# Six consecutive rows of a batch in one partition, and the second layer's slots filled in the middle norm

## The diff under test

In f0, n1 and f1 partition p now holds rows 6p to 6p + 5 of a batch; the row numbers, the transposes of the sums (f0) and the copy of the transposed norm (n1) are reordered to fit. The fill gives each partition one run of consecutive slots, and a tile of 384 slots is read with 3 consecutive slots in a partition. The fill of the second layer's slots moves from tok to the norm stage, behind its loads on SyncE's queue, with its own memset and iota on GpSimd; the norm stage has 8 buffers instead of 4.

```diff
--- before.py
+++ after.py
@@ -162,7 +162,7 @@
         ident = m.sb("ident", [128, 128])
         consts, spare = m.sb("consts", [T, 2, NT]), m.sb("spare", [T, 1])
         x = m.sb("x", [C_IN, B, L])
-        empty = m.sb("empty", [128, slots[-1].shape[0] // 128, D + 1])
+        empty = m.sb("empty", [128, slots.shape[0] // 128, D + 1])
         ypad = m.sb("ypad", [D, 2, L + 2])
         conv, act = m.sb("conv", [D, 2, L]), m.sb("act", [D, 2, L])
         xt, h0 = m.sb("xt", [T, 2, NT, D]), m.sb("h0", [T, 3, NT, D])
@@ -198,9 +198,7 @@
             for b in range(2, B):
                 sp.dma_start(x[:, b], a["x"][b]).then_inc(x_loaded[b], 16)
             sp.wait_ge(empty_made, 2)
-            for s in slots:
-                n = s.shape[0] // 128
-                sp.dma_start(s.rearrange("(s p) c -> p s c", p=128), empty[:, 0:n]).then_inc(filled, 16)
+            sp.dma_start(slots.rearrange("(p s) c -> p s c", p=128), empty[:]).then_inc(filled, 16)
             for b in range(B):
                 sp.wait_ge(res_ready, b + 1)
                 sp.dma_start(res0_s[b].rearrange("(k p) c -> p k c", p=T), res[:, b % 2]).then_inc(res_stored[b % 2], 16)
@@ -208,7 +206,7 @@
                 sp.dma_start(xln_s[2 * b], fwd[:, b % 2]).then_inc(fwd_stored[b % 2], 16)
                 sp.wait_ge(bwd_ready, b + 1)
                 sp.dma_start(xln_s[2 * b + 1], bwd[:, b % 2]).then_inc(bwd_stored[b % 2], 16)
-            sp.wait_ge(filled, 16 * len(slots))
+            sp.wait_ge(filled, 16)
             for s in range(2):
                 sp.wait_ge(res_stored[s], 16 * B // 2)
                 sp.wait_ge(fwd_stored[s], 16 * B // 2)
@@ -974,9 +972,9 @@
             run(dve, turn)
 
 
-def stage_norm(nc, a, stage, h_in, added, xT_s, res_s):
-
-    S = 4
+def stage_norm(nc, a, stage, h_in, added, xT_s, res_s, slots):
+
+    S = B
     with ExitStack() as ctx:
         m = Mem(nc, ctx, stage)
         ident = m.sb("ident", [128, 128])
@@ -985,16 +983,19 @@
         xn, xT = m.sb("xn", [T, 2, NT, D]), m.sb("xT", [D, S, L])
         stats, mv = m.sb("stats", [T, 2, NT, 6]), m.sb("mv", [T, 2, NT, 2])
         var_eps, rstd = m.sb("var_eps", [T, 2, NT]), m.sb("rstd", [T, 2, NT])
+        empty = m.sb("empty", [128, slots.shape[0] // 128, D + 1])
         pb = [m.ps(f"pb{s}") for s in range(2)]
 
         ident_made, consts_set, dve_step = m.sem("ident_made"), m.sem("consts_set"), m.sem("dve_step")
         loaded = [m.sem(f"loaded{s}") for s in range(S)]
         h_ready, var_ready, rstd_ready, xn_ready = m.sem("h_ready"), m.sem("var_ready"), m.sem("rstd_ready"), m.sem("xn_ready")
+        empty_made, filled = m.sem("empty_made"), m.sem("filled")
         turned, xT_ready = m.sem("turned"), m.sem("xT_ready")
         stored = [m.sem(f"stored{s}") for s in range(S)]
 
         def tiles(ap):
-            return ap.rearrange("(k p) c -> p k c", p=T)
+
+            return ap.rearrange("(p k) c -> p k c", p=T)
 
         block = m.block()
 
@@ -1006,6 +1007,9 @@
                     sp.wait_ge(xn_ready, b - S + 1)
                 sp.dma_start(h[:, b % S], tiles(h_in[b])).then_inc(loaded[b % S], 16)
                 sp.dma_start(y[:, b % S], tiles(added[b])).then_inc(loaded[b % S], 16)
+            sp.wait_ge(empty_made, 2)
+            sp.dma_start(slots.rearrange("(p s) c -> p s c", p=128), empty[:]).then_inc(filled, 16)
+            sp.wait_ge(filled, 16)
 
         @block.tensor
         def _(pe):
@@ -1026,7 +1030,8 @@
                 act.wait_ge(turned, b + 1)
                 if b >= S:
                     act.wait_ge(stored[b % S], 32 * (b // S))
-                nc.scalar.activation(split(xT[:, b % S]), halves(pb[b % 2]), ACT.Copy).then_inc(xT_ready, 1)
+                nc.scalar.activation(xT[:, b % S].rearrange("d (p a k) -> d a k p", a=2, k=3),
+                                     pb[b % 2][:, :, 0:3 * T].rearrange("d a (k p) -> d a k p", k=3), ACT.Copy).then_inc(xT_ready, 1)
                 act.wait_ge(xT_ready, b + 1)
                 act.dma_start(xT_s[b], xT[:, b % S]).then_inc(stored[b % S], 16)
             for s in range(S):
@@ -1055,6 +1060,10 @@
         @block.gpsimd
         def _(pool):
             make_identity(nc, pool, ident, ident_made)
+            nc.gpsimd.memset(empty[:], 0.0).then_inc(empty_made, 1)
+            pool.wait_ge(empty_made, 1)
+            nc.gpsimd.iota(empty[:, :, D].bitcast(mybir.dt.int32), pattern=[[128, empty.shape[1]]], base=2 * B * L,
+                           channel_multiplier=1).then_inc(empty_made, 1)
             pool.wait_ge(consts_set, 1)
             for b in range(B):
                 pool.wait_ge(var_ready, b + 1)
@@ -1206,7 +1216,7 @@
             def load_xg(i):
                 if i >= NX:
                     sp.wait_ge(y_put[i % 3], 16 * G * ((i - NX) // 3 + 1))
-                sp.dma_start(xg[:, i % NX], xs_s[i * P:(i + 1) * P].rearrange("(g p) c -> p g c", p=128)).then_inc(xg_loaded[i % NX], 16)
+                sp.dma_start(xg[:, i % NX], xs_s[i * P:(i + 1) * P].rearrange("(p g) c -> p g c", p=128)).then_inc(xg_loaded[i % NX], 16)
 
             sp.wait_ge(bias_stored, 16)
             for s in range(2):
@@ -1243,7 +1253,7 @@
                     pe.wait_ge(turned_ready, b - 1)
                 for k in range(NT):
                     last = nc.tensor.transpose(pa[b % 2][0:T, k // 3, (k % 3) * D:(k % 3 + 1) * D],
-                                               sums[:, b % 2, k * T:(k + 1) * T], ident[:])
+                                               sums[:, b % 2].rearrange("d (p k) -> d k p", k=NT)[:, k], ident[:])
                 last.then_inc(turn_done, 1)
 
             def turn_back(b):
@@ -1471,8 +1481,8 @@
             pool.sem_inc(mats_made, 1)
 
             def name_rows(r, b):
-                nc.gpsimd.iota(xn[:, b, :, D].bitcast(I32), pattern=[[T, NT]], base=r * B * L + b * L,
-                               channel_multiplier=1).then_inc(ids_made, 1)
+                nc.gpsimd.iota(xn[:, b, :, D].bitcast(I32), pattern=[[1, NT]], base=r * B * L + b * L,
+                               channel_multiplier=NT).then_inc(ids_made, 1)
 
             for b in range(B):
                 name_rows(0, b)
@@ -2300,11 +2310,11 @@
 
 
 def stages(nc, a, out, xln, mix, brow, xT, h, xn, xs, ys, wsc, pool_sems):
-    stage_tok(nc, a, xln, h[0], xs)
+    stage_tok(nc, a, xln, h[0], xs[0])
     stage_mamba(nc, a, xln, brow, mix)
     stage_moe(nc, a, "f0", 1, h[0], xs[0], ys, wsc[0], pool_sems[0:B + 3], mixed=mix, res_s=h[1])
     rows_of_y = ys[0:B * L].rearrange("(b l) c -> b l c", b=B)
-    stage_norm(nc, a, "n1", h[1], rows_of_y, xT[1], h[3])
+    stage_norm(nc, a, "n1", h[1], rows_of_y, xT[1], h[3], xs[1])
     stage_attn(nc, a, xT[1], h[3], h[4])
     stage_moe(nc, a, "f1", 2, h[4], xs[1], ys, wsc[1], pool_sems[B + 3:], affine=(a["f1_ln_g"], a["f1_ln_b"]), out=out)
 
```

## The computation

```python
h = tok(x)                                     # (8, 750, 128), ends in a layer norm
h = h + mamba_both_ways(layernorm(h))
h = h + moe_top1(layernorm(h))                 # 8 experts, 128 -> 512 -> 128
h = h + attention(layernorm(h))
h = h + moe_top2(layernorm(h))
# an MoE: logits = h @ Wr; choose 1 or 2 experts of 8 for each row;
# y = gelu(h @ W1[e] + b1[e]) @ W2[e] + b2[e], times the gate for top 2
```

## The kernel as it stood

| | |
|---|---|
| time before, median of 3 runs | 4149.32 us (4132.36 to 4157.0) |
| the profiled execution, its own time | 4137.41 us |
| its span in the profile | 4135.7 us |
| busy share PE / DVE / ACT / POOL | 73% / 67% / 53% / 71% |
| mean granted TensorE clock | 0.851 |
| DMA over the span | 287872 packets, 381.05 MB, mean 92 GB/s |
| of them under 512 B / under 2 KB | 29975 / 250133 |
| fill of the slots, 7546.5 KB and 4450.5 KB, issue to landing | 75.7 us and 30.0 us |
| mb_bb<-brow, 750 KB in rows of 3000 B, issue to landing | 5.6 us (median) |
| norm stage, first load issued / first issue of the next stage | 2117.33 us / 2221.98 us |
| the last stage's first load / end of the span | 3517.30 us / 4135.7 us |

### Profiler output for the unedited kernel

The page is one execution under the profiler, slowest core; times in us unless marked ns, Lnnn a source line. Parts: engine busy times, 40 slices in busy tenths (PEclk is TensorE's granted clock), DMA queues, the critical chain, the costliest instruction groups (busy, mean ns, idle before and its releaser), DMA issues. The chain is left out here.

```text
span 4135.7 us, 56117 instructions
## 1 busy us (share of the span) xinstructions
PE 3008.5 (73%) x13196; PEld 2085.9 (50%) x13196; DVE 2785.9 (67%) x5666; ACT 2171.8 (53%) x4363; POOL 2926.0 (71%) x3129
## 2 busy tenths in 40 slices
PE   4288888988888888631823899999999998303880
PEld 2134444444444444331821688888888897203770
DVE  4288888888888988661731677778778786512662
ACT  3355555555555555360611677778768776502650
POOL 5389898988888988775423779779779775465550
PEclk7589999999998999855965899999999999556995
DMA  9344444443444443362632011111111110423763
GB/s 148 102 123 107 104 107 101 102 102 96 98 100 109 106 104 97 89 203 75 227 116 81 23 27 28 35 27 25 35 28 30 28 31 20 152 68 101 237 202 91
DMA packets 287872, 381.05 MB, mean 92 GB/s; under 512 B 29975, under 2 KB 250133, under 8 KB 277541
## 3 DMA queue, kind: packets, MB, share of 16 engines
q1 hardware_dynamic: 237180, 312.13, 29.8%
q10 hardware_dynamic: 32872, 43.67, 3.1%
q0 software_dynamic: 17472, 21.66, 1.7%
HBM read 269.85 MB, written 82.86 MB: 85 GB/s over the span
## 5 line engine op out<-in xcount | busy, mean ns | idle before, releaser
L879 POOL TENSOR_TENSOR mb_dbu<-mb_du,mb_bb 128x375 f32<-128x375 f32 x1024 | 942.1, 942 | 134.7 <-DVE mb_du L918 70.1
L830 ACT ACTIVATE mb_da<-mb_dt,mb_a_neg 128x375 f32<-128x375 f32 x1024 | 558.3, 569 | 339.8 <-DVE mb_hs L965 297.8
L2213 POOL TENSOR_TENSOR at_pr<-at_pr,at_gs 125x750 f32<-125x750 f32 x384 | 551.9, 1437 | 30.1
L720 PE MATMUL mb_py<-mb_hcd,mb_ident 128*128 128x375 f32 x1152 | 530.5, 547 | 29.3 <-DVE mb_hcd L957 29.1
L2119 DVE TENSOR_TENSOR at_plo<-at_pt,at_phi 125x375 fp32r<-125x375 f32 x768 | 385.2, 543 | 167.3 <-ACT at_phi L2022 155.0
L965 DVE TENSOR_TENSOR_SCAN mb_hs<-mb_da,mb_hs,mb_dbu 128x375 f32<-128x375 f32 x512 | 487.4, 983 | 13.2 <-ACT mb_da L830 9.7
L965 DVE TENSOR_TENSOR_SCAN mb_hs<-mb_da,mb_dbu 128x375 f32<-128x375 f32 x512 | 455.1, 923 | 58.3 <-ACT mb_da L830 28.2
L865 POOL TENSOR_TENSOR mb_hcp<-mb_hs,mb_cc 128x375 f32<-128x375 f32 x448 | 424.6, 948 | 88.6 <-DVE mb_hs L965 82.5
L2022 ACT ACTIVATE at_phi<-at_pt 125x375 fp32r<-125x375 f32 x768 | 331.6, 483 | 146.7 <-PE at_pt L1927 136.5
L2138 DVE TENSOR_REDUCE at_nm<-at_sc 125x1 f32<-125x750 f32 x384 | 356.5, 928 | 55.5 <-PE at_sc L1915 55.3
L957 DVE TENSOR_TENSOR mb_hcd<-mb_hs,mb_cb 128x375 f32<-128x375 f32 x576 | 301.4, 525 | 127.9 <-PE mb_cb L703 125.0
(11 more groups left out here) (238 smaller groups left out, 6187.7 us busy)
## 6 DMA issues: line engine op xcount, KB each, us to landing
mb_bb<-brow SPq DMA_DIRECT2D x128, 750.0 KB, 5.6
f_wb<-wsc SPq DMA_DIRECT2D x62, 1028.0 KB, 5.3
mb_cc<-brow SPq DMA_DIRECT2D x224, 187.5 KB, 3.3
wsc<-f_ws ACTq DMA_DIRECT2D x16, 1024.0 KB, 6.3
at_khh<-at_khh SPq DMA_DIRECT2D x64, 187.5 KB, 2.5
at_kll<-at_kll SPq DMA_DIRECT2D x64, 187.5 KB, 2.9
f_xg<-xs SPq DMA_DIRECT2D x62, 193.5 KB, 5.5
f_wf<-in_f_W ACTq DMA_DIRECT2D x32, 256.0 KB, 5.8
```

Source lines behind the costliest of these rows:

```text
L720: nc.tensor.matmul(py[:, c, 0:H], ident[:], (hcp if by_pool(n) else hcd)[:, x % 4], start=False, stop=(at_j % (UNITS // 2) >= UNITS // 2 - ...
L830: nc.scalar.activation(da[:, j % DA, 0:H], dt[:, d, c, k * H:(k + 1) * H], ACT.Exp, scale=a_neg[:, d, c, n:n + 1]).then_inc(da_ready, 1)
L879: nc.gpsimd.tensor_tensor(dbu[:, j % 4], du[:, d, c, k * H:(k + 1) * H], bb[:, g % 4, n % BN], ALU.mult).then_inc(dbu_ready, 1)
L2213: nc.gpsimd.tensor_tensor(pr[:, u % 3], pr[:, u % 3], gs[:, c:c + 1].to_broadcast([T, L]), ALU.mult).then_inc(scaled, 1)
```

## A guess before measuring

The prediction took DMA, not an engine, to set the pace where the change acts; savings of 25 + 15 + 10 + 6 + 24 = 80 us led from 4149 to 4070 us, with a range of 4035 to 4108.

## Measured

Change in run time: -0.94%.

| | before | after |
|---|---|---|
| time, median of 9 runs | 4145.65 us (4132.36 to 4159.2) | 4104.86 us (4092.2 to 4119.49) |
| the profiled execution, its own time / span | 4137.41 / 4135.7 us | 4110.1 / 4108.4 us |
| packets in the span | 287872 | 213449 |
| packets on SyncE's queue / on ScalarE's queue | 237180 / 32872 | 177756 / 17872 |

The ratio of after to before is 0.9906, with a 95% interval of 0.9883 to 0.9929: the change saves about 39 us, 0.9%, half of what was forecast.

The account below looks back on a forecast made before the run.

Parts of the forecast that it names:

- the other four parts: Forecast savings outside the first stage: norm 15 us, first MoE's routing 10, start of the last stage 6, its end 24.
- First stage: Tok stage: with less fill in long runs, the first store is not held and the stage ends about 25 us earlier.
- Middle norm: Norm between the layers: loads in 3 KB runs save, the added fill costs; 15 us counted as saved.
- the loads save some 40 us: In the norm: a pair of loads falls from about 11 us to 5.6 in 3 KB runs, saving some 40 us.
- The other term: In the norm: 7.7 MB of added fill take about 35 us at 220 GB/s, beside the stores.
- its way to the other side: Norm grows 40 us, the end saves nothing, first stage finds another limit: about 4175 us; slower had chance 0.03.
- Routing of the first MoE: Routing part of f0: adds wait 41.4 us for loads; longer runs were to save 10 us.
- Start of the last stage: First load of f1: 10.61 us, perhaps 4 after the change, saving 6 us.
- End of the last stage: Last loads and stores of f1: long runs for stores and the loads' DRAM side save 24 of about 85 us.

## Review

### Why the prediction was right in direction and twice too large

**The main cause of the gain is the run length of the fill in the first stage.** Before, two fills of the slots, 12.3 MB together, in rows of 516 B kept all DMA engines full (share 1.12 to 1.27) at 154 to 174 GB/s, and the first store behind them held the queue for 30.5 us. With only the fill's runs made long, and nothing else of the change, the kernel already stood at 0.9909 of its time (0.988 to 0.9938), the whole change at 0.9906 (0.9883 to 0.9929). In that run both fills passed at up to 461 GB/s, the store held the queue for 0.29 us, and the first stage was 22.6 us shorter; the part of its gain beyond that lies in stages whose code is the same and whose times vary from trace to trace. Of the 80 us forecast, the first stage brought its 25, and the other four parts, 55 us together, brought 9.

**First stage: 25 us forecast, 27.6 measured.** Right in the mechanism: the store waited for the fill, and with the wait gone the batches behind it start earlier, at 9.65 to 10.7 us apart. The wait alone was worth 22.6 us, by the run in which only the runs of the fill were made long. The other 5 us, which the forecast did not have, fit GpSimd's memset of the tile that the fill reads: it is shorter by 5 us (7.5 instead of 12.7 us) and stands ahead of the first batch's work, and the first store comes at 57.2 instead of 61.7. The forecast gave the gain to two things together, fewer bytes and longer runs. Each was enough to remove the wait: with short runs and the second fill moved, the first stage took 134.3 us; with both fills in place and long runs, 140.3; before, 163.0.

**Middle norm: 15 forecast, 2.1 measured.** The form was right, a saving by the loads and a cost of the added fill, but both terms were too large. The failed term is the loads, "the loads save some 40 us": the new rows are worth 15.3 us there (with the old rows put back, the norm took 117.8 us instead of 102.5). The forecast had a pair of loads go from 11 us to 5.6; the adds that take them came 11.05 us apart before and 9.3 after. The other term was 35 us for the added fill, of which the count of 15 saved charges 25: with the fill back in the first stage the norm took 91.8 us, so it costs 10.7, and DMA had room for it (priced at 220 GB/s; 409 went through between 2150 and 2160 us, loads and stores included). In short rows, and with nothing else changed, the moved fill made the norm 41 us longer, which is what the prediction feared in its way to the other side; in long runs, with the old rows and 8 buffers, it was 13 us longer.

**Why the loads did not halve.** The forecast took its rate from a transfer of 750 KB in 3 KB runs that landed in 5.6 us, but that one has 128 partitions and these have 125. What held them most was that a transfer of 125 partitions keeps a part of the engines idle. In the end of the last stage, with its loads landing in 3 KB runs, exactly 5 packets of loads and stores were in flight for 86% of the time (counted from the starts and durations of the packets, 4018 to 4080 us). With each load of the changed kernel cut into one of 120 and one of 5 partitions, the same pieces and bytes, most often 15 packets were in flight in the norm, at a DMA share of 0.92, and for the fill of 128 partitions in the first stage it is 16; the norm fell from 102.5 to 77.6 us, the adds' wait for data from 41.3 to 5.7 us, the end of the last stage from 97.8 to 64.6, and the kernel from 4105 to 4043 us. That two transfers are under way in place of one isn't the reason, as a load and a store of 125 partitions together still had 5 packets in flight.

The Trainium skill, page DMA: Bandwidth & Descriptors, section "Why a DMA increments its semaphore by 16 and not by 1", says that a transfer uses the largest number of engines up to 16 that divides the slowest dimension of both its sides; for 125 that is 5, for 120 it is 15. The traces agree: 5 packets in flight with 125 partitions and 15 with 120, and in the end of the last stage a DMA share of 0.34 with 125, stores included, where 5 of 16 engines are 0.31, and 0.61 with 120.

**Routing of the first MoE: 10 forecast, 2.8 measured.** The mis-sized term is the 10 us for the stage's loads. The forecast took it from a row in which the adds wait 41.4 us, but that row names `f_fb<-mix`, two transfers a batch with 128 partitions that the change does not touch; of the three loads of a batch only the residual, `f_res<-h`, has the new rows. The adds waited 5 us less (36.2), since they share the queue with it, but the eight adds still took 78.6 us from the first to the last, 79.0 before. The whole stage took 379 to 385 us in all traces, with the old rows 381.1, so even the 2.8 us are within its spread.

**Start of the last stage: 6 forecast, 1.1 measured** (the first load, 10.61 to 9.47 us, and 10.41 with the old rows put back). The term took a first load of 4 us. It too has 125 partitions; that this is what keeps it at 9.47 wasn't tried on this load.

**End of the last stage: 24 forecast, 3.3 measured.** The prediction said that the loads may keep their 512 B pieces, and they did, by the count of packets. It then counted 24 us all the same, for the stores and the DRAM side. That is the failed step: 8 stores with 5000 packets fewer and long runs on the DRAM side of the loads brought 3.3 us together at most. Making the loads land in 3 KB runs gave 13.0 us, and the split into 120 and 5 partitions 33.2.

The sum of what these stages gave is 36 us (27.6 + 2.1 + 2.8 + 3.3), near the 39 of the ratio. In the pair of traces, Mamba, attention and the part of f1 up to its last loads were 2.8, 1.3 and 4.6 us longer after; the first two are unchanged code. The third has the new rows in it, and whether they cost something there is open: it took 521 to 527 us in the traces with the new rows and 510 to 525 in those with the old.

### What to carry to other kernels

A bulk write between a stage's loads and its stores is priced by its pieces: look for a store that holds its queue for tens of microseconds behind it, and lengthen the runs before moving the bytes; moving 7.7 MB in 516 B rows, with nothing else changed, took 29 us out of one stage and put 41 into another, and the kernel stood at 1.0009 of its time. Before the pieces of a transfer are made longer, compare the DMA share with the GB/s: here a share above 1 at 154 to 174 GB/s meant that pieces were the limit, and a share of 0.34 while the queue was held meant that engines stood idle and that the number of partitions in a transfer was what to change. Take the price of a transfer only from one with the same number of partitions, and before a wait is counted as saved, read in its row which transfer it waits for and whether the change touches that one.

### What the runs showed of the hardware

- Fills from SBUF to DRAM in rows of 516 B moved 154 to 174 GB/s with the DMA share at 1.12 to 1.27; in runs of 36 and 60 KB they moved 380 to 461 GB/s at a share of 0.88 to 1.07.
- The 16 loads of the norm, 375 KB each with 125 partitions, took SyncE's queue 78 us to issue in pieces of 512 B (from 2117.3 to 2195.1 us before the change; 76 us with 8 buffers) and 51 us in pieces of 3 KB (2089.7 to 2140.6 after it). The adds behind them show less of it: 11.05 and 9.3 us apart. Cut at partition 120, the same loads in 3 KB pieces took 17 us to issue (2081.8 to 2098.9).
- Loads and stores of 125 partitions in 3 KB pieces, from two queues together, had exactly 5 packets in flight for 86% of the time (4018 to 4080 us, with the last loads landing in 3 KB runs); loads cut into 120 and 5 partitions most often had 15 (2082 to 2099 us), and a fill of 128 partitions exactly 16 for 84% (18 to 30 us).
- A load whose rows lie side by side in DRAM but 516 B apart in SBUF still went in pieces of 512 B: the 16 last loads kept 750 packets each, and landing in 3 KB runs took off exactly 10000.
- ScalarE's copy out of PSUM that writes consecutive values six elements apart took 1.47 us for 128x750; with both sides in order it took 0.80 us. There are eight of them, in a stage in which ScalarE waits 91.5 us for TensorE.
